# Cross-attention and experts on one core: the order of key products, a weight split and a weight load in the first slots

**Profiler page.** How to read it: one execution, slowest core, us unless ns; L and a number is a source line. 1 busy time by engine, 2 the same in 40 slices (tenths; PEclk the granted TensorE clock), 3 DMA queues, 4 the chain that set the end, 5 groups by cost and what they waited for, 6 DMA issues and landing times.

```text
span 321.3 us, 6642 instructions
## 1 busy us (share of the span) xinstructions
PE 309.7 (96%) x1914; PEld 263.6 (82%) x1914; DVE 282.7 (88%) x622; ACT 242.1 (75%) x877; POOL 226.2 (70%) x351
## 2 busy tenths in 40 slices
PE   7997999999999999999999999999999999998984
PEld 7474778888888889889888888889888888887863
DVE  4799998999989998999889998899889988888873
ACT  2798898768787777677887777678887777687731
POOL 5799969888878788387785788487784794465200
PEclk9999999999999999999999999999999999999995
DMA  7902321201000100001000100001000100001000
GB/s 237 338 4 67 100 82 65 68 16 35 1 2 17 50 2 1 0 19 51 0 1 18 45 5 0 0 16 49 0 0 0 34 2 0 2 1 34 2 0 33
DMA packets 7081, 11.23 MB, mean 35 GB/s; under 512 B 912, under 2 KB 5392, under 8 KB 7056
## 3 DMA queue, kind: packets, MB, share of 16 engines
q1 hardware_dynamic: 6480, 9.62, 9.1%
q0 software_dynamic: 288, 1.05, 1.0%
q10 hardware_dynamic: 288, 0.26, 0.2%
HBM read 9.88 MB, written 1.05 MB: 34 GB/s over the span
## 4 chain that ended last, share of the span: by engine, by line
PE 79%; DVE 10%; issue 3%; ACT 3%; POOL 3%; DMA 1%; DVEq 0%; SPq 0%; POOLq 0%; ACTq 0%
PE ps_tr L1239 9%; PE ps_pT L1239 7%; PE ps_o L1234 5%; PE ps_s L1234 4%; PE ps_s L1236 4%; PE ps_o L1235 4%; PE ps_o L1236 4%; PE ps_s L1235 4%; PE ps_q L1235 4%; PE ps_q L1236 4%; PE ps_q L1234 4%; PE ps_kv L1236 4%; PE ps_kv L1235 3%; PE ps_pT L1235 3%; PE ps_pT L1234 3%; PE ps_pT L1236 3%
## 5 line engine op out<-in xcount | busy, mean ns | idle before, releaser
L696 ACT ACTIVATE probs<-ps_s,sbias,qscale 128x256 f32<-128x256 f32 x116 | 64.3, 562 | 35.1 <-DVE sbias L961 34.9
L821 DVE TENSOR_TENSOR pT_lo<-ps_pT,pT_hi 128x512 fp32r<-128x512 f32 x64 | 43.6, 683 | 6.5 <-ACT pT_hi L565 6.4
L565 ACT ACTIVATE pT_hi<-ps_pT 128x512 fp32r<-128x512 f32 x64 | 38.1, 598 | 8.6 <-PE ps_pT L1239 8.6
L263 POOL TENSOR_TENSOR qrot<-qprod 128x256 f32<-128x256 f32 x31 | 22.9, 738 | 29.3 <-DVE qprod L855 28.9
L1239 PE MATMUL ps_pT<-ident,probs 128*128 128x128 f32 x256 | 38.2, 273 | 1.4 <-DVE probs L990 0.5
L1234 PE MATMUL ps_s<-kT_lo,qT_hi 128*128 128x256 f32 x128 | 38.7, 303 | 0.3 <-DVE qT_lo L821 0.2
L470 POOL TENSOR_TENSOR probs<-probs,rsums_pool 128x512 f32<-128x512 f32 x31 | 32.9, 1060 | 8.6 <-DVE rsums_pool L1191 8.6
L855 DVE TENSOR_TENSOR qprod<-ps_q,q_tab 128x1024 f32<-128x1024 f32 x31 | 37.8, 1221 | 0.9 <-PE ps_q L1259 0.2
L954 DVE TENSOR_REDUCE ps_o<-ps_s 128x2 f32<-128x512 f32 x58 | 37.4, 687 | 0.4 <-PE ps_s L1236 0.4
L1239 PEld LDWEIGHTS ps_pT<-ident,probs 128*128 128x128 f32 x256 | 30.6, 140 | 8.1 <-issue 1.3
L1236 PE MATMUL ps_s<-kT_hi,qT_hi 128*128 128x256 f32 x128 | 36.0, 281 | 0.0
(11 more groups left out here) (240 smaller groups left out, 993.4 us busy)
## 6 DMA issues: line engine op xcount, KB each, us to landing
w_raw<-in_weights SPq DMA_DIRECT2D x9, 512.0 KB, 3.4
x_ln<-in_x SPq DMA_DIRECT2D x8, 128.0 KB, 2.3
w_hi<-in_weights POOLq DMA_DIRECT2D x2, 512.0 KB, 6.7
x_res<-in_x SPq DMA_DIRECT2D x8, 128.0 KB, 2.1
out<-later_tokens SPq DMA_DIRECT2D x8, 128.0 KB, 1.9
ctx_raw<-in_ctxT SPq DMA_DIRECT2D x6, 128.0 KB, 2.1
w_raw<-in_weights SPq DMA_DIRECT2D x2, 256.0 KB, 5.0
ffn_in_w<-in_experts_in SPq DMA_DIRECT2D x1, 136.0 KB, 5.7
```

Source lines behind the costliest of these rows:

```text
L565: return a_.activation(dst, src, ACT.Copy)
L696: ins = a_.activation(probs[:, h, :], ps_s[h // 2][:, (h % 2) * KEYS:(h % 2 + 1) * KEYS], ACT.Exp, bias=sbias[:, h:h + 1], scale=qscale[:, ...
L821: return v_.tensor_tensor(dst, src, hi.bitcast(F32), ALU.subtract)
```

**Old kernel.**

| | before |
|---|---|
| median of 3 runs | 322.58 us |
| profiled execution, own time | 323.05 us |
| its span in the trace | 321.3 us |
| granted TensorE clock, mean | 0.989 |
| TensorE busy | 309.7 us, 96% |
| VectorE busy | 282.7 us, 88% |
| ScalarE busy | 242.1 us, 75% |
| GpSimd busy | 226.2 us, 70% |
| chain that ended last | PE 79%, DVE 10%, issue 3%, ACT 3%, POOL 3%, DMA 1% |

**Reference program.**

```python
def reference(x, ctx, pos, itok, Wq, Wk, Wv, Wo, q_norm_w, k_norm_w, router_w, down_w, up_w):
    h = layernorm(x)
    q = rms_norm((h @ Wq.T).reshape(8, 128, 16, 128), q_norm_w)
    kv_in = concatenate([ctx, h], axis=1)                 # 256 keys of a batch
    k = rms_norm((kv_in @ Wk.T).reshape(8, 256, 4, 128), k_norm_w)
    v = (kv_in @ Wv.T).reshape(8, 256, 4, 128)
    q, k = rope(q, itok), rope(k, concatenate([pos, itok], axis=1))
    probs = softmax(q @ k.T / sqrt(128))                  # 4 query heads share one key/value head
    x = x + (probs @ v) @ Wo.T
    h = layernorm(x)
    w = softmax(h @ router_w.T)                           # 8 experts, the 2 best are kept
    gate = w * top2_mask(w)
    a = silu(h @ down_w.T)                                # 16 units of each expert
    return x + sum_over_experts(gate * (a @ up_w.T))
```

**Patch.** In slot 0 VectorE makes the key products of the next batch's context behind the first low half of the probabilities, where they had stood ahead of the queries' low part. The second half of the value weight (`wV`) is split ahead of the queries' low part, where it had stood between the two low halves. SyncE issues the load of `wO + 1` ahead of the load of the third context, where it had stood behind it. No instruction is added or left out.

```diff
--- before.py
+++ after.py
@@ -239,8 +239,8 @@
         w_late = {0: (wQ + 1,), 1: (wQ + 2, wO), 2: (wQ + 3, wO + 1), 3: (wO + 2,), 5: (wO + 3,)}
         w_scaled = {4: (wO, 1)}
         w_whole = {2: wQ + 1, 3: wQ + 2}
-        w_before_q = {1: (wQ, 0), 4: (wQ + 3, 0), 6: (wO + 2, 1)}
-        w_between_p = {0: (wV, 1), 1: (wQ, 1), 3: (wO, 0), 4: (wQ + 3, 1), 5: (wO + 2, 0)}
+        w_before_q = {0: (wV, 1), 1: (wQ, 0), 4: (wQ + 3, 0), 6: (wO + 2, 1)}
+        w_between_p = {1: (wQ, 1), 3: (wO, 0), 4: (wQ + 3, 1), 5: (wO + 2, 0)}
 
 
         first_trig, later_trig = slice(0, 2 * HALF), slice(2 * HALF, 2 * B * HALF)
@@ -331,8 +331,6 @@
 
             def more_weights():
 
-                sp.wait_ge(s_wlo[wQ], 2)
-                load_w(sp, wO + 1)
                 sp.wait_ge(s_wlo[wQ + 1], 2)
                 load_w(sp, wO + 2)
                 sp.wait_ge(s_wlo[wQ + 2], 2)
@@ -351,6 +349,9 @@
                 if b < B:
                     after(sp, s_x2, g)
                     sp.dma_start(x_res[:, :], x_rows[rows(0), :]).then_inc(s_xres, 16)
+                if b == 0:
+                    sp.wait_ge(s_wlo[wQ], 2)
+                    load_w(sp, wO + 1)
                 if b + 2 < B:
                     sp.wait_ge(s_chi, g + KV)
                     sp.wait_ge(s_clo, g + KV)
@@ -1016,10 +1017,8 @@
                     gate_step(g - s, 1)
                 if n in w_whole:
                     split_w(w_whole[n])
-                if s < 2 and b + 1 < B:
-                    if n == 0:
-                        dve.wait_ge(s_ktab, KV + KV // 2)
-                    elif s == 0:
+                if s < 2 and b + 1 < B and n > 0:
+                    if s == 0:
                         dve.wait_ge(s_ktab, g + 2 * KV)
                     else:
                         dve.wait_ge(s_kadd, g - s + KV + 2)
@@ -1042,6 +1041,9 @@
                     v_.tensor_scalar(xn2[:, :], x2[:, :], mv[:, 1, 0:1], None, ALU.subtract).then_inc(s_xn2, KV)
                 if n < GROUPS:
                     p_low(g, 0)
+                if n == 0:
+                    dve.wait_ge(s_ktab, KV + KV // 2)
+                    k_products(KV, 1, 0)
                 if n in w_between_p:
                     split_half(*w_between_p[n])
                 if gating:
```

**Outcome.** The kernel needs nearly the same time, 0.25% more.

| | before | after |
|---|---|---|
| median | 322.73 us (22 runs) | 323.79 us (22 runs) |
| lowest, highest | 321.64, 323.56 us | 322.47, 324.44 us |
| ratio after to before | | 1.0025, 95% interval 1.0014 to 1.0036 |
| profiled execution, own time | 323.05 us | 322.65 us |
| its span | 321.3 us | 320.9 us |

The account below looks back on a forecast made before the run. The prediction took slots 0 to 2 as bound by a chain that changes engine often. A delay of 1.55 us less 0.25 us for the early load made about 1.3 us slower, 323.9 us, range 322.3 to 325.2.

Parts of the forecast that it names:

- The end of the products: Slot 0, VectorE: in the new order the key products end near 31.7 us in place of 29.28.
- the lower end of 1.3 us: Slot 0: the second low half is 1.3 us late, not 1.8, if the weight half runs shorter away from GpSimd work.
- ScalarE's order: Slot 0, ScalarE: squares (1.11 us) stay ahead of the second high half (0.58 us), so the second low half starts near 33.4.
- The score reduction waits for that step alone: Slot 1's first score reduction waits only for the second low half, so 1.3 to 1.8 us should reach the end.
- the sum of the prediction: Whole kernel: 1.55 us of delay less 0.25 us for the early load, about 1.3 us slower.
- No slack behind it: Behind slot 0's second low half the rows show no slack, so the 1.3 to 1.8 us delay reaches the end.
- the strongest way out: Slot 1's idle time absorbs the late second half; only the 0.25 us gain remains, giving 322.3 us.
- The split: Slot 0, VectorE: weight half (1.26 us) and products (1.21 us) swap at nearly one length, so VectorE's own sum stands.
- The load: Slot 2: the early output weight load removes TensorE's idle 0.25 us.
- The size: Whole kernel: about 1.3 us slower, 323.9 us; slower by over 0.5% had chance 0.43, within 0.5% 0.5.

**Why the prediction was right on the time, and where a step of it failed.**

**The main cause of the outcome.** The key products of slot 0 are made 2 us later, and what reads them is late with them. The longest way goes over ScalarE, whose squares of the keys wait 2.13 us for the products and keep the second high half of the probabilities behind them. With only the products moved behind the first low half the kernel took 324.22 us, a ratio of 1.0058 (1.0036 to 1.0080), and slot 5's score reduction came 1.51 us later against slot 0's than before; with both VectorE moves and the old place of the load it came 1.49 us later. The early load gives a part back, and the whole change ends at 323.79 us, 1.0025 (1.0014 to 1.0036).

**The end of the products.** I forecast that they would end near 31.7 us instead of 29.28, with the weight's half at 1.26 us ahead of them. On the time axis of the kernel before (1.07 us added) they ended at 31.31: the half took 0.92 us and not 1.26, which I had allowed for in the lower end of 1.3 us.

**ScalarE's order.** I forecast that ScalarE would still square the keys ahead of its second high half, so that the second low half would start 1.3 to 1.8 us late and the next score reduction with it. It held: ScalarE waited 2.13 us for the products, VectorE 1.76 us for the high half, and slot 1's reduction came 1.50 us later. With the squares moved behind the high half in the changed kernel, slot 1's reduction came 9.59 us behind slot 0's, in place of 11.43 (before 9.93). The Trainium skill, "TensorE: Matmul & The Clock Gate", section "Architectural detail: the array is 16× 32×32, not 1× 128×128", calls the queues of ScalarE and VectorE strictly first in, first out; the 2.13 us ahead of the squares, with a finished input for the high half lying behind them, agree.

**"The score reduction waits for that step alone" is the step that failed.** It is true of that one reduction, but I took the late second low half for the only way by which the late products reach the end. With the squares moved away, half of the delay was still there at slot 29 (0.67 of 1.37 us). Both kernels have the early load; against the kernel before with that load alone it is 0.87 of 1.57 us. The products also feed GpSimd's rotation and norm of the keys, and the queries' rotation of slot 1 stands behind these on GpSimd: TensorE waited 0.86 us for it. With a key table of slot 0 put into GpSimd's wait for the products as well, slot 5 came 0.54 us earlier, at 47.49 us in place of 48.03, and the kernel took 322.59 us, a ratio of 1.0005 (0.9987 to 1.0023). What is left against the early load alone is 0.34 us at slot 5 and 0.41 at slot 29. The traces show a third way for it: ScalarE's squares are still late, its other work stands behind them, and the first exponential of slot 1 starts at 11.73 us behind slot 0's reduction in place of 11.30. No run mended that one, so its share is not shown. The ways run side by side, so their times do not add: the sum of the prediction needed only the longest, and it came out right for slot 1. A repair of that one way alone gives back only about half.

**No slack behind it.** I gave as the strongest way out that slot 1's waits would absorb the delay. They did not: the 1.50 us at slot 1 were still 1.49 us at slot 2 of the same pair of traces, and 1.49 us at slot 5 where the load kept its old place.

**The split.** I took its move for a mere swap with the products. Alone, ahead of the queries' low part with the products still there too, it cost a ratio of 1.0032 (1.0012 to 1.0051) and 0.58 us at slot 5 of its trace, where TensorE waited 1.31 us for that low part in place of 0.71. Together with the products' move it costs nothing: slots 5 and 29 stand at the same place with it and without it (48.82 and 48.84, 266.87 and 266.88 us).

**The load.** I put 0.25 us for TensorE's wait. The traces show 0.13 to 0.20 us at slots 5 and 29. The timed runs show more: the load's move alone gave a ratio of 0.9978 (0.9965 to 0.9991), 0.3 to 1.1 us. Why timed runs gain more than the profiled ones is open: one profile of each kernel shows one landing time of that load, and I ran nothing that lengthens it. Sorted after the fact by the granted clock, the five runs with the load moved at 0.988 to 0.990 have a median of 322.81 us, and the fourteen runs of the kernel before at these clocks 323.06 us, which is 0.25 us; so a different mix of executions can be behind the rest.

**The size.** I forecast 1.3 us slower. The traces say 1.37, the timed ratio 0.8 (0.45 to 1.2). That 323.79 us lies so near the forecast 323.9 us is in part luck, since the forecast started from 322.58 us, and the kernel before has 322.73 us over 22 runs. The timed runs of the changed kernel fall in two bunches: eight from 322.47 to 322.85 us at a mean granted clock of 0.997 or 0.998, and fourteen from 323.54 to 324.44 us at 0.989 to 0.993. The fourteen alone lie 1.25 us above the kernel before by their medians. Of the 49 runs of the kernel before whose clock is on record, one reads above 0.994. So the 0.8 us is an average over different kinds of execution, and whether the change itself makes the one kind more frequent is not shown.

**What to carry to other kernels.**

When a step is moved back on one engine, list every engine that reads its result and, on each of them, what stands behind that reader in its fixed order; the delay goes to all of these, also to work that has nothing to do with the data. Two swapped steps of equal length leave their own engine as it was and still cost up to the distance moved, if the one that moves back has readers and the one that moves forward has none that are waiting. Where two late ways run side by side, mending one gives back only the difference, so take the second from the chain of the mended kernel before judging the first.

**What the runs showed of the hardware.**

**The start of an execution varies by more than the change.** TensorE first runs 28 transposes while the weights arrive. In the profiled execution of the kernel before they took 5.89 us, in that of the changed kernel 4.81 us, with the same instructions:

```profile
1.86 5.89 PE L1239 MATMUL ps_tr<-ident 128*128 128x128 f32 x28 [1.86 <-POOL ident L390]
```

```profile
1.86 4.81 PE L1241 MATMUL ps_tr<-ident 128*128 128x128 f32 x28 [1.86 <-POOL ident L391]
```

Slot 0 followed 1.07 us earlier. In the eight profiled executions, one of each kernel, these 28 took 4.62 to 6.15 us, and the first score reduction always started 16.36 to 16.38 us plus that duration after the start of the span: the whole difference arises in these transposes. The granted clock in the profile reads 1.00 there in both, so the rows do not show the cause. The Trainium skill, "TensorE: Matmul & The Clock Gate", "Part 1: The HAM clock gate (the "warmup" mystery)", says that the clock of a TensorE that starts from idle rises at a point that differs from run to run; the durations are in keeping with that, and no row here proves it.

**The last microseconds vary too.** These are windows of the kernel before and of the changed kernel over TensorE alone (stretch, its length, busy time and count, granted clock, DMA share, GB/s):

```profile
310.00:314.00 4.00, 3.18 (x21) 1.00 0.00 0
314.00:318.00 4.00, 2.64 (x13) 0.56 0.09 33
318.00:321.00 3.00, 0.61 (x2) 0.50 0.12 44
```

```profile
310.00:314.00 4.00, 3.18 (x20) 1.00 0.00 0
314.00:318.00 4.00, 2.15 (x14) 1.00 0.09 33
318.00:321.00 3.00, 0.20 (x1) 0.68 0.12 44
```

In the kernel before the granted clock falls to the lower level (1.2 GHz) shortly after 314 us, in the changed one only after 318 us, after the same work with the same gaps; the tail, from slot 29's score reduction to the end, took 33.68 and 32.98 us. The higher level up to 318 us was also granted in the trace of the load's move alone (mean 0.997), and there the tail is 33.0 us; in the other five traces it took 33.64 to 33.90 us. Start and tail together make 1.8 us between the two executions compared here, more than the change costs, and the timed runs of the kernel before alone spread over 1.9 us (321.64 to 323.56). So two traces are compared slot by slot and not by their spans.

**VectorE and GpSimd hold each other up.** In the kernel before, the split of half a weight took 1.26 us; GpSimd's rotation had started just ahead of it:

```profile
30.36 0.74 POOL L264 TENSOR_TENSOR krot<-kprod 128x256 f32<-128x256 f32 x1
30.39 1.26 DVE L821 TENSOR_TENSOR w_lo<-w_raw,w_hi 128x512 fp32r<-128x512 f32 x1
```

In the changed kernel the same split took 0.92 us: it started at 26.98 us, when GpSimd's multiply of the probabilities (26.27 us, 1.09 us long) had 0.38 us left. With the products alone moved it took 0.68 us; there it had started first, at 30.53 us, and GpSimd's rotation, started at 30.70 us, took 1.10 us in place of 0.73. The Trainium skill, "SBUF — State Buffer", section "🔬 SBUF: two separate sides", says that the port pair that the two share is an exclusive lock, held for a whole instruction by whichever starts first. These rows agree in who is held up; a full wait would give 1.39, 1.06 and 1.24 us by the same rows, 0.13 to 0.14 us more than each measured.
